# First unit's q split moved to GpSimd beside k on VectorE, paired exps and maxima in units 4 and 7, and new step places for every unit

## The chip, the core and the metric

The kernel runs on one core of one Trainium2 chip. The metric is the device time of one execution in microseconds; the kernel before has a median of 864.01 us over 3 runs (863.93 to 864.89).

## The reference

The input is x of shape [4, 512, 128]. Three layers are applied, each to the layer norm of x and added back to it:

```
x = x + 0.5 * ffn(layernorm(x))
x = x + attn(layernorm(x))
x = x + 0.5 * ffn(layernorm(x))
```

`attn` projects the left 64 channels to q, k and v of 16 heads with 4 channels each, takes a softmax over all 512 keys and multiplies by Wo. `ffn` holds an attention of its own (16 heads of 8 channels, rope on q and k, softmax over the 512 tokens of a batch), an RMS norm, then a shared SwiGLU MLP and 8 experts in 2 groups of which a router picks 2 for each token, and a second RMS norm:

```
shared = swiglu(flat @ W_shared_in) @ W_shared_out
h = swiglu(flat @ W1_shared)
routed = sum over e of (h @ W2_experts[e]) * w[:, e:e + 1]
out = rmsnorm(x + shared + routed)
```

## The kernel before, in words

The work is 12 units, one for each layer and batch: units 0 to 3 and 8 to 11 are ffn units, units 4 to 7 attention units. A unit has three phases. **Prep** takes the layer norm, projects q, k and v, and splits q and k into three bfloat16 parts each (h, m, l: a cast, the rest, a cast, the rest), which go to memory (qk_parts) and come back spread over partitions as q_aug and k_aug. **Scores** are computed twice, in 64 tiles of 128 x 512 each time: `max_scores` (L757 on PE, L972 on VectorE) finds each query's maximum, and `exp_scores` (L791 or L779 on PE, L1153 on ScalarE) computes the scores transposed, with the negated maximum as three more rows of q_aug, and takes exp. `weigh_v` (L818 or L807) multiplies four exp tiles by v. **Post** does the output projection, norm, router, MLP (`mlp_up` L867, `shared_out` L874, `expert` L882) and the final add.

The maxima go in 2 or 4 pieces a unit: `max_parts` on GpSimd splits a piece (L1257 to L1265), `max_rows` turns it on PE (L765), ScalarE copies it to maxT (L1145), and SP sends it through memory: L678 writes max_parts_rows, L684 to L694 read it back into q_aug. PE waits for that load ahead of the piece's first exp.

The order is one list of steps, made by `plan()` and walked by every engine; each takes the steps that have work for it and runs them in that order. Time is counted in places, 64 to a unit: while unit t takes its exps, unit t+1 takes its maxima, unit t-1 its post steps and unit t+2 its prep steps. The tables PREP..., POST... and MAX_LATE say at which place a step stands. Every step that needs PSUM takes one of 7 banks (`mlp_up` two): `Banks.take` gives the bank whose `free_at` is lowest and adds the step's HOLD, in tenths of a place. HOLD is a guess made when the program is written; on the chip a step waits on a semaphore until its bank's reader is done, whatever the table said.

In an attention unit a head's score product has 36 rows (39 with the maxima), and heads lie in two halves of the PE array: rows from 0 or from 64 (`half_of`, `first_row`). In an ffn unit it has 72 (75) rows and there is one half.

Unit 0 is special, since nothing runs beside it. VectorE, not GpSimd, makes both of its splits (VECTOR_SPLITS), through one set of buffers (rope_c, rope_s, qf). Its q_aug and k_aug are loaded in four pieces of four heads, q on SP's queue, k on ScalarE's. PE's first maximum waits for piece 0 of both, and SP's loads of later weights (`late_load`, L668) wait until all pieces have landed. The order of its q loads is set by these lines:

```
if qk == 0:
    if u + i == 1 and i:
        k_stored(queue)
```

Of the kernel before, what the change touches and what calls it, by code (L numbers as in the profile page):

```python
# [28 lines left out]
ALU = mybir.AluOpType  # L29
# [24 lines left out]
VECTOR_SPLITS = {0}  # L54
LAST = UNITS - 1
VECTOR_EXPERTS = {LAST, LAST + 1}
# [15 lines left out]
def is_ffn(u):  # L72
    return u // B != 1
# [106 lines left out]
class Banks:  # L180
# [10 lines left out]
    def take(self, name, u, place):  # L191
# [12 lines left out]
        for i, _, _, then in uses:  # L204
# [4 lines left out]
PREP_FIRST = {"norm_stats": [1], "norm_apply": [6], "x_transpose": [12], "qk_project": [13, 29],  # L209
              "qk_split": [27, 33], "v_project": [28], "stack": [29, 35]}  # L210
PREP = {"norm_stats": [0], "norm_apply": [10], "x_transpose": [13], "qk_project": [23, 35], "qk_split": [30, 47],
        "v_project": [31], "stack": [41, 55]}
PREP_SECOND = {"norm_stats": [22], "norm_apply": [26], "x_transpose": [51], "qk_project": [54, 64],
               "qk_split": [62, 73], "v_project": [65], "stack": [65, 78]}
PREP_THIRD = {"norm_stats": [15], "norm_apply": [18], "x_transpose": [22], "qk_project": [25, 34],
              "qk_split": [29, 53], "v_project": [26], "stack": [41, 68]}
PREP_ATTN = {"norm_stats": [7], "norm_apply": [11], "x_transpose": [15], "qk_project": [18, 35],
             "qk_split": [28, 35], "v_project": [18], "stack": [33, 37]}
PREP_THIRD_ATTN = {"norm_stats": [6], "norm_apply": [10], "x_transpose": [13], "qk_project": [17, 37],
                   "qk_split": [25, 37], "v_project": [16], "stack": [40, 47]}  # L220
PREP_LAST_ATTN = {"norm_stats": [7], "norm_apply": [12], "x_transpose": [15], "qk_project": [18, 36],
                  "qk_split": [35, 62], "v_project": [19], "stack": [38, 64]}

POST = {"heads_out": [4, 4], "heads_transpose": [8], "out_project": [10], "rms_stats": [12, 60], "rms_apply1": [16],
        "x1_transpose": [19], "logits": [24], "mlp_up": [26, 27, 34, 34], "router": [28, 31, 35, 37, 38, 39, 39, 44],
# [1191 lines left out]
```

## Time and profile before

| | |
|---|---|
| median of 3 runs | 864.01 us |
| the profiled execution | 863.97 us, of which the span is 862.2 us |
| PE busy | 810.3 us (94%) |
| VectorE busy | 672.4 us (78%) |
| ScalarE busy | 498.6 us (58%) |
| GpSimd busy | 349.9 us (41%) |
| mean granted PE clock | 0.976 of full |

PE's busy time is the time in which at least one matmul runs, so two that run at once count once. The first maximum's matmul starts at 30.09 us, the first exp's at 46.31 us, unit 11's last exp ends at 829.0 us.

### The profile page before, as it was taken

What the parts mean: (1) busy time and instruction counts of PE and PEld (TensorE: products, weight loads), DVE (VectorE), ACT (ScalarE), POOL (GpSimd) and SP (SyncE); (2) the same over time, 40 slices, a digit from 0 to 9 for tenths busy, and PEclk for the clock granted to TensorE, in tenths of its full rate; (3) what the DMA queues carried; (4) which work ended last, traced back from release to release, by engine and by line L of the source; (5) the groups of instructions that cost most, each with busy time, mean ns of one, the idle gap of its engine ahead of it and who ended that gap; (6) DMA issues with size and microseconds to landing.
All of it is one profiled execution on the core that took longest, in us unless ns stands there. A gap on an engine that the chain in (4) does not pass through costs nothing.

```text
span 862.2 us, 13324 instructions
## 1 busy us (share of the span) xinstructions
PE 810.3 (94%) x4362; PEld 305.2 (35%) x4362; DVE 672.4 (78%) x1311; ACT 498.6 (58%) x1063; POOL 349.9 (41%) x766
## 2 busy tenths in 40 slices
PE   3589999999999999999998999999999999999995
PEld 2122334434333333333322223233344344345453
DVE  5786998778759767876989998899986688683356
ACT  1045775456537636753787777767764475377441
POOL 2163425462543354254333434325143813443453
PEclk9587999999999999999999999999999999999999
DMA  3453311120100010001011130403102200000000
GB/s 109 139 148 90 88 61 47 31 73 3 47 32 1 22 58 3 2 21 59 3 40 40 45 109 22 128 8 94 60 15 62 76 15 2 2 14 3 1 13 13
DMA packets 25048, 38.81 MB, mean 45 GB/s; under 512 B 6596, under 2 KB 22212, under 8 KB 23372
## 3 DMA queue, kind: packets, MB, share of 16 engines
q1 hardware_dynamic: 23873, 36.25, 14.6%
q10 hardware_dynamic: 1107, 1.72, 0.6%
q8 instruction: 35, 0.57, 0.3%
q14 instruction: 33, 0.27, 0.1%
HBM read 28.01 MB, written 9.50 MB: 44 GB/s over the span
## 4 chain that ended last, share of the span: by engine, by line
PE 71%; DVE 14%; POOL 5%; ACT 4%; issue 4%; DMA 3%; ACTq 0%; POOLq 0%; DVEq 0%
PE ps_out L818 16%; PE ps L757 13%; PE ps L791 12%; PE ps L882 11%; DVE maxes L972 9%; PE ps L867 6%; PE ps L737 2%; ACT probs L1153 2%; PE ps_out L807 2%; PE ps L779 2%; PE ps L874 2%; PE ps L744 1%; PE ps L845 1%; DVE src L1052 1%; DMA max_parts_rows<-maxT 1%
## 5 line engine op out<-in xcount | busy, mean ns | idle before, releaser
L1153 ACT ACTIVATE probs<-ps 128x512 f32<-128x512 f32 x768 | 416.8, 596 | 256.1 <-PE ps L791 233.0
L972 DVE TENSOR_REDUCE maxes<-ps 128x1 f32<-128x512 f32 x768 | 481.1, 681 | 67.8 <-PE ps L757 66.1
L757 PE MATMUL ps<-k_aug,q_aug 72*128 72x512 bf16 (+1 forms) x768 | 259.0, 392 | 17.7 <-DMA k_aug<-qk_parts 14.8
L791 PE MATMUL ps<-q_aug,k_aug 75*128 75x512 bf16 (+1 forms) x704 | 243.6, 385 | 6.1 <-DMA q_aug<-max_parts_rows 3.1
L818 PE MATMUL ps_out<-probs,v_aug 128*18 128x512 f32 x1408 | 187.1, 604 | 4.4 <-ACT probs L1153 3.1
L757 PEld LDWEIGHTS ps<-k_aug,q_aug 72*128 72x128 bf16 (+1 forms) x768 | 66.0, 98 | 190.9 <-issue 140.7
L882 PE MATMUL ps<-w,hidden 128*128 128x512 f32 x256 | 118.4, 596 | 1.0 <-DVE hidden L1029 1.0
L791 PEld LDWEIGHTS ps<-q_aug,k_aug 75*128 75x128 bf16 (+1 forms) x704 | 61.5, 97 | 136.3 <-issue 78.9
L1065 DVE TENSOR_TENSOR prod<-ps,gate 128x512 f32<-128x512 f32 x56 | 38.7, 691 | 58.8 <-PE ps L882 51.3
L1257 POOL TENSOR_SCALAR max_parts<-maxes 128x16 bf16<-128x16 f32 (+1 forms) x38 | 10.3, 271 | 151.1 <-DVE maxes L972 151.1
L1347 POOL TENSOR_TENSOR prod<-prod 128x512 f32<-128x512 f32 x28 | 35.5, 1268 | 73.3 <-DVE prod L1065 43.5
L882 PEld LDWEIGHTS ps<-w,hidden 128*128 128x128 f32 x256 | 47.1, 190 | 45.6 <-issue 42.3
L867 PE MATMUL ps<-x1T,w_in 128*128 128x512 f32 (+1 forms) x144 | 60.3, 549 | 0.2 <-ACT probs L1153 0.2
L818 PEld LDWEIGHTS ps_out<-probs,v_aug 128*18 128x18 f32 x1408 | 23.7, 96 | 70.2 <-ACT probs L1153 35.3
L1029 DVE SCALAR_TENSOR_TENSOR hidden<-hidden,ps 128x512 f32<-128x512 f32 (+1 forms) x36 | 22.6, 628 | 21.4 <-ACT hidden L1207 21.0
L867 PEld LDWEIGHTS ps<-x1T,w_in 128*128 128x128 f32 x144 | 26.1, 190 | 19.8 <-issue 16.3
L1239 POOL TENSOR_SCALAR var_eps<-mean_var 128x4 f32<-128x4 f32 x12 | 2.8, 233 | 71.2 <-DVE mean_var L929 71.2
L1207 ACT ACTIVATE hidden<-ps 128x512 f32<-128x512 f32 (+1 forms) x36 | 19.7, 549 | 17.4 <-PE ps L867 17.2
L591 POOL TENSOR_TENSOR rope_c<-qf,parts 128x512 f32<-128x512 f32 (+1 forms) x22 | 25.4, 1156 | 1.8
L595 POOL TENSOR_TENSOR parts<-rope_c,parts 128x512 bf16<-128x512 f32 (+1 forms) x22 | 25.4, 1156 | 1.8
L1119 ACT ACTIVATE xT<-ps 128x512 f32<-128x512 f32 (+1 forms) x12 | 7.1, 593 | 31.0 <-PE ps L729 31.0
L575 POOL TENSOR_TENSOR rope_s<-rope_s,sinT 128x512 f32<-128x512 f32 x14 | 17.7, 1267 | 17.8 <-DVE rope_s L962 17.8
(127 smaller groups left out, 739.3 us busy)
## 6 DMA issues: line engine op xcount, KB each, us to landing
q_aug<-qk_parts SPq DMA_DIRECT2D x7, 1152.0 KB
k_aug<-qk_parts SPq DMA_DIRECT2D x21, 384.0 KB
qk_parts<-parts SPq DMA_DIRECT2D x45, 128.0 KB, 2.3
q_aug<-qk_parts SPq DMA_DIRECT2D x12, 288.0 KB
k_aug<-qk_parts SPq DMA_DIRECT2D x24, 96.0 KB
qk_parts<-parts SPq DMA_DIRECT2D x24, 64.0 KB, 2.0
k_aug<-qk_parts ACTq DMA_DIRECT2D x12, 96.0 KB
X<-in_x_dram SPq DMA_DIRECT2D x4, 256.0 KB, 4.2
```

Source lines behind the costliest of these rows:

```text
L591: seq(eng.tensor_tensor(rest[0:rows, :], q, h, ALU.subtract))
L595: eng.tensor_tensor(l, rest[0:rows, :], m, ALU.subtract).then_inc(part_done, 1)
L757: pe.matmul(bank(use[i]), q_aug[p0:p1, r, at, qt * 128:(qt + 1) * 128], k_aug[p0:p1, r, at, :], start=True, stop=True).then_inc(bank_full[ ...
L791: pe.matmul(bank(use[i]), k_aug[p0:p1, r, at, kt * 128:(kt + 1) * 128], q_aug[p0:p1, r, at, :], start=True, stop=True).then_inc(bank_full[ ...
L818: mm = pe.matmul(ps_out[COL * c:COL * c + 2 * VW, :], v_aug[:, r, kt, 4 * (g // 2) + c, x0:x0 + 2 * VW], probs[:, n % P_RING, c, :], start ...
L867: pe.matmul(bank(use[i])[:, cols], w_in[:, c // 2, c0:c0 + 128], x1T[:, cols], start=True, stop=True)\
L882: mm = pe.matmul(o, hidden[:, 2 + k, t * 128:(t + 1) * 128], w2[:, k, half * EPG:(half + 1) * EPG, :].rearrange("p e n -> p (e n)"), start ...
L972: dve.tensor_reduce(maxes[:, u % 2, qt, at:at + 1], full(use[0]), AX.X, ALU.max).then_inc(bank_free[use[0][0]], 1)
L1029: ins = dve.scalar_tensor_tensor(out=hidden[:, c, cols], in0=hidden[:, c, cols], scalar=1.0, in1=full(use[0])[:, cols], op0=ALU.add, op1=A ...
L1065: dve.tensor_tensor(prod[:, n % 2, half, :, :], o, gate[:, t, half * EPG:(half + 1) * EPG].unsqueeze(2) .to_broadcast([128, EPG, C]), ALU. ...
L1153: act.activation(probs[:, step % P_RING, c:c + exp_run(u), :], both(use), ACT.Exp, scale=scale)\
L1347: seq(pool.tensor_tensor(p[:, 0, :, :], p[:, 0, :, :], p[:, 1, :, :], ALU.add))
```

## The change

It does five things.

1. `VECTOR_SPLITS` holds (unit, q or k) pairs, with only (0, 1) in it: unit 0's k is split by VectorE, its q by GpSimd. VectorE still does rope for both (new function `rotate`, signalled by `first_rotated`). Unit 0's k uses slices of `hidden` as buffers, so neither waits for the other, and has a part semaphore of its own. PE projects k ahead of v.
2. Pieces 1 to 3 of unit 0's q_aug wait for piece 0 of q and of k to have landed, where they waited for k's parts to be stored.
3. In the stretches in which units 4 and 7 take their exps (`TOGETHER_UNITS`), exps stand at even places only, two by two, and maxima too.
4. Every unit has its own tables of places, and MAX_LATE is changed.
5. HOLD is changed for ten kinds of step, for instance qk_project 37 to 25, heads_transpose 41 to 32, expert 33 to 27, mlp_up 22 to 28, so nearly all steps take another bank.

The rows of maxima still go through memory, in as many pieces.

```
-VECTOR_SPLITS = {0}
+VECTOR_SPLITS = {(0, 1)}
+TOGETHER_UNITS = {4, 7}
...
-PREP_FIRST = {"norm_stats": [1], "norm_apply": [6], "x_transpose": [12], "qk_project": [13, 29],
+PREP_0 = {"norm_stats": [6], "norm_apply": [11], "x_transpose": [16], "qk_project": [25, 27], "qk_split": [25, 34],
...
-MAX_LATE = [39, 33, 23, 14, 16, 18, 22, 24, 25, 21, 15, 18, 14]
+MAX_LATE = [40, 33, 23, 18, 16, 17, 22, 24, 25, 21, 15, 15, 13]
...
-HOLD = {"x_transpose": 29, "qk_project": 37, "v_project": 32, "heads_transpose": 41, "out_project": 23,
+HOLD = {"x_transpose": 29, "qk_project": 25, "v_project": 20, "heads_transpose": 32, "out_project": 17,
...
-    if u and (is_ffn(u) != is_ffn(u - 1) or u in MAX_PAIRS):
+    if u and (is_ffn(u) != is_ffn(u - 1) or u - 1 in TOGETHER_UNITS or u in MAX_PAIRS):
         m += 1 - m % 2
-    return start + m * (end - start) // TILES
+    return together(start + m * (end - start) // TILES)
+
+def together(place):
+
+    return place - place % 2 if place // TILES in TOGETHER_UNITS else place
...
+        def rotated(u, qk):
+
+            if u == 0 and qk:
+                return hidden[:, 0, :], hidden[:, 1, :], hidden[:, 2, :]
+            return rope_c[:, :], rope_s[:, :], qf[:, :]
...
                 if qk == 0:
-                    if u + i == 1 and i:
-                        k_stored(queue)
+                    if u == 0 and i == 1:
+                        queue.wait_ge(first_loaded[0], 16 * FIRST_DMAS)
...
+                    if u == 0:
+                        released(dve, use[0])
+                        rotate(dve, seq, own_wait, u, qk).then_inc(first_rotated, 1)
-                elif name == "qk_split" and u in VECTOR_SPLITS:
+                elif name == "qk_split" and (u, args[0]) in VECTOR_SPLITS:
                     split(dve, seq, own_wait, u, *args)
```

**Where it moves instructions.** First, VectorE in unit 0's prep, from q's first rope product on. Before:

```order
L960 TENSOR_TENSOR rope_c<-ps,cosT 128x512
L962 STREAM_SHUFFLE rope_s<-ps 128x512
L575 TENSOR_TENSOR rope_s<-rope_s,sinT 128x512
L580 TENSOR_TENSOR qf<-rope_c,rope_s 128x512
L589 CAST parts<-qf 128x512
L591 TENSOR_TENSOR rope_c<-qf,parts 128x512
L593 CAST parts<-rope_c 128x512
L595 TENSOR_TENSOR parts<-rope_c,parts 128x512
L960 TENSOR_TENSOR rope_c<-ps,cosT 128x512
```

Now:

```order
L1005 TENSOR_TENSOR rope_c<-ps,cosT 128x512
L1007 STREAM_SHUFFLE rope_s<-ps 128x512
L609 TENSOR_TENSOR rope_s<-rope_s,sinT 128x512
L614 TENSOR_TENSOR qf<-rope_c,rope_s 128x512
L1005 TENSOR_TENSOR hidden<-ps,cosT 128x512
L1007 STREAM_SHUFFLE hidden<-ps 128x512
L609 TENSOR_TENSOR hidden<-hidden,sinT 128x512
L614 TENSOR_TENSOR hidden<-hidden 128x512
L633 CAST parts<-hidden 128x512
```

The four operations of q's split are gone from between q's rope and k's; they now stand on GpSimd.

Second, PE in the stretch of unit 4's exps, about a quarter in (L791 and L835 are exps, L757 and L801 maxima, L818 and L862 the product with v). Before:

```order
L737 MATMUL ps<-xT,awq 64x512
L791 MATMUL ps<-q_aug,k_aug 128x512
L757 MATMUL ps<-k_aug,q_aug 128x512
L791 MATMUL ps<-q_aug,k_aug 128x512
L757 MATMUL ps<-k_aug,q_aug 128x512
L852 MATMUL ps<-ident,src 128x128 x4
L791 MATMUL ps<-q_aug,k_aug 128x512
L757 MATMUL ps<-k_aug,q_aug 128x512
L791 MATMUL ps<-q_aug,k_aug 128x512
L765 MATMUL ps<-identb,max_parts 96x128
```

Now:

```order
L896 MATMUL ps<-ident,src 128x128 x4
L835 MATMUL ps<-q_aug,k_aug 128x512 x2
L801 MATMUL ps<-k_aug,q_aug 128x512 x2
L862 MATMUL ps_out<-probs,v_aug 18x512 x4
L835 MATMUL ps<-q_aug,k_aug 128x512 x2
L801 MATMUL ps<-k_aug,q_aug 128x512 x2
L902 MATMUL ps<-w_gate,x1T 128x10 x4
L781 MATMUL ps<-xT,awq 64x512
L835 MATMUL ps<-q_aug,k_aug 128x512 x2
```

Exps and maxima stand in twos, and the two of a pair lie in opposite halves. Counted over a stretch by `half_of`, disjoint pairs of score matmuls that are neighbours on PE and lie in opposite halves are 46 before and 62 now in unit 4's, 29 and 44 in unit 7's, 57 and 50 in unit 5's, 57 and 57 in unit 6's, 23 and 24 in unit 3's.

Third, PE from unit 11's last exps on, once the last products with v are near (L807 and L851). Before:

```order
L807 MATMUL ps_out<-probs,v_aug 18x256 x8
L874 MATMUL ps<-w_out,hidden 128x128 x4
L833 MATMUL ps<-ident,heads 128x128 x4
L882 MATMUL ps<-w,hidden 128x512 x4
L839 MATMUL ps<-ident,attn 128x128 x2
L845 MATMUL ps<-wo,attnT 128x128 x2
```

Now:

```order
L918 MATMUL ps<-w_out,hidden 128x128 x4
L851 MATMUL ps_out<-probs,v_aug 18x256 x8
L926 MATMUL ps<-w,hidden 128x512 x2
L877 MATMUL ps<-ident,heads 128x128 x4
L926 MATMUL ps<-w,hidden 128x512 x2
L883 MATMUL ps<-ident,attn 128x128 x2
```

The product of the shared MLP stands ahead of the last product with v, and the turning of the heads between two experts' halves.

## Rows read from the trace of the kernel before

**Rows 1.** The page: the span, and the busy time of each engine.

```profile
span 862.2 us, 13324 instructions
PE 810.3 (94%) x4362; PEld 305.2 (35%) x4362; DVE 672.4 (78%) x1311; ACT 498.6 (58%) x1063; POOL 349.9 (41%) x766
```

**Rows 2.** Windows: stretch, length, busy PE, PEld, DVE, ACT, POOL, clock, DMA share, GB/s.

```profile
0.00:30.10 30.10, 7.82 (x21) 4.55 (x22) 15.50 (x46) 3.10 (x6) 6.14 (x16) 0.82 0.45 126
30.10:46.30 16.20, 14.41 (x35) 4.73 (x35) 15.59 (x28) 0.87 (x2) 4.41 (x9) 0.61 0.32 101
46.30:109.70 63.40, 59.76 (x290) 19.16 (x290) 53.03 (x99) 37.38 (x73) 28.29 (x48) 0.89 0.40 110
...
341.30:414.00 72.70, 69.82 (x368) 23.68 (x368) 56.38 (x106) 43.13 (x97) 32.35 (x75) 1.00 0.08 25
414.00:461.10 47.10, 43.41 (x293) 12.47 (x293) 42.03 (x83) 37.44 (x77) 16.03 (x33) 1.00 0.07 20
461.10:508.40 47.30, 44.12 (x295) 12.64 (x295) 44.64 (x87) 36.76 (x74) 19.41 (x35) 1.00 0.23 63
508.40:560.20 51.80, 51.44 (x298) 14.24 (x297) 46.66 (x90) 37.23 (x74) 19.44 (x35) 1.00 0.28 84
...
829.00:862.20 33.20, 23.18 (x96) 12.84 (x96) 20.89 (x63) 5.00 (x21) 13.31 (x52) 0.95 0.06 17
```

**Rows 3.** Windows again: the first 12 us of unit 4's stretch.

```profile
341.30:353.30 12.00, 10.42 (x76) 3.77 (x76) 11.78 (x31) 7.98 (x17) 2.08 (x3) 1.00 0.00 0
```

**Rows 4.** The chain of waits, first 30 us: start, length, what.

```profile
14.74 0.44 DVE parts L589
...
17.12 0.63 DVE rope_c L960
...
20.40 3.00 DMA qk_parts<-parts
...
24.93 5.02 DMA k_aug<-qk_parts
```

**Rows 5.** Timeline of SP's queue: start, length, what.

```profile
19.37 7.71 SPq L624 DMA_DIRECT2D q_aug<-qk_parts  x4
38.15 0.36 SPq L668 DMA_DIRECT2D wo<-in_ffn_Wo_dram  x1
```

**Rows 6.** Groups by form, GpSimd: the split's two kinds of operation.

```profile
L591 POOL TENSOR_TENSOR rope_c<-qf,parts 128x512 f32<-128x512 f32 x14 | 16.2, 1158 | 1.1
L589 POOL CAST parts<-qf 128x512 bf16<-128x512 f32 x14 | 8.6, 611 | 0.9
```

**Rows 7.** Timelines at 127 and 281 us, then GpSimd's line as a group by form.

```profile
126.95 1.12 DVE L1002 SCALAR_TENSOR_TENSOR src<-src,rms,n 128x128 f32<-128x128 f32 x4
...
280.90 1.13 DVE L1002 SCALAR_TENSOR_TENSOR src<-src,rms,n 128x128 f32<-128x128 f32 x4
281.07 0.34 POOL L1257 TENSOR_SCALAR max_parts<-maxes 128x32 bf16<-128x32 f32 x1 [0.74 <-DVE maxes L972]
...
L1257 POOL TENSOR_SCALAR max_parts<-maxes 128x32 bf16<-128x32 f32 x10 | 3.0, 304 | 11.3 <-DVE maxes L972 11.2
```

**Rows 8.** PE's timeline in unit 5's stretch.

```profile
443.44 0.39 PE L757 MATMUL ps<-k_aug,q_aug 36*128 36x512 bf16 x1
443.44 0.60 PE L791 MATMUL ps<-q_aug,k_aug 39*128 39x512 bf16 x2
444.62 0.39 PE L757 MATMUL ps<-k_aug,q_aug 36*128 36x512 bf16 x1 [0.35 <-DVE maxes L972]
```

**Rows 9.** The chain of waits at 94 us: one score matmul of an ffn unit.

```profile
94.44 0.22 PE ps L757
```

**Rows 10.** The chain of waits: a piece of maxima through memory; the tail.

```profile
56.44 6.19 DMA max_parts_rows<-maxT
...
830.08 1.09 PE ps L874 x8
```

**Rows 11.** PE's timeline: the wait behind that piece.

```profile
64.34 0.61 PE L791 MATMUL ps<-q_aug,k_aug 75*128 75x512 bf16 x1 [2.87 <-DMA q_aug<-max_parts_rows]
```

More of the change, by code:

```diff
@@ L215 @@
[L215 to L225, printed above, removed]
-        "shared_out": [38], "expert": [41, 44, 45, 49, 53, 53, 53, 54], "rms_apply2": [64], "ffn_out": [67]}
@@ new lines @@
+POST_3 = {"heads_out": [3, 3], "heads_transpose": [6], "out_project": [7], "rms_stats": [12, 64], "rms_apply1": [15],
+          "x1_transpose": [19], "logits": [23], "mlp_up": [27, 29, 30, 34],
+          "router": [26, 28, 29, 43, 44, 44, 44, 46], "shared_out": [39], "expert": [44, 47, 47, 50, 51, 52, 54, 57],
+          "rms_apply2": [67], "ffn_out": [72]}
+POST_4 = {"heads_out": [4, 4], "heads_transpose": [7], "out_project": [15], "attn_out": [41]}
+POST_5 = {"heads_out": [4, 8], "heads_transpose": [11], "out_project": [20], "attn_out": [25]}
@@ new lines @@
+POST_6 = {"heads_out": [2, 2], "heads_transpose": [6], "out_project": [15], "attn_out": [25]}
+POST_7 = {"heads_out": [3, 3], "heads_transpose": [8], "out_project": [10], "attn_out": [25]}
+POST_8 = {"heads_out": [4, 6], "heads_transpose": [8], "out_project": [10], "rms_stats": [11, 68],
+          "rms_apply1": [15], "x1_transpose": [19], "logits": [25], "mlp_up": [22, 32, 37, 38],
+          "router": [35, 36, 40, 40, 42, 42, 44, 44], "shared_out": [42], "expert": [45, 47, 51, 53, 57, 59, 59, 64],
+          "rms_apply2": [73], "ffn_out": [89]}
@@ new lines @@
+POST_11 = {"heads_out": [40], "heads_transpose": [41], "out_project": [43], "rms_stats": [46], "rms_apply1": [50],
+           "x1_transpose": [51], "logits": [55], "mlp_up": [55, 58, 59, 60],
+           "router": [55, 55, 58, 60, 64, 64, 66, 68], "shared_out": [64], "expert": [66, 69, 75, 83]}
+POST_12 = {"heads_out": [4], "heads_transpose": [6], "out_project": [7], "rms_stats": [7], "rms_apply1": [14],
+           "x1_transpose": [25], "logits": [28], "mlp_up": [34, 42, 48, 58],
+           "router": [38, 38, 56, 65, 74, 76, 76, 102], "shared_out": [103], "expert": [104, 104, 108, 112]}
@@ L317, in plan @@
         if i % exp_run(i // TILES) == 0:
-            put(i, "exp_scores", i // TILES, i % TILES // 4, i % 4)
+            put(together(i), "exp_scores", i // TILES, i % TILES // 4, i % 4)
     for i in range(LATE):
@@ L1243, in _ @@
                     pool.tensor_tensor(rstd[:, :], var_eps[:, :], power[:, :], ALU.pow).then_inc(rstd_done, 1)
-                elif name == "qk_split" and u not in VECTOR_SPLITS:
+                elif name == "qk_split" and (u, args[0]) not in VECTOR_SPLITS:
                     split(pool, seq, own_wait, u, *args)
```

133 lines of the change are left out of this document (78 added, 55 removed).

## The prediction

> **What bounds the kernel now.** I read the page first. PE is busy for 810.3 of 862.2 us [rows 1], so 51.9 us are left in which it does nothing, and beyond them the change can only gain where it makes PE's own work shorter. The windows, one for each unit's exps, say where the idle time lies [rows 2]. Before the first exp, at 46.3 us, PE is idle for 30.10 - 7.82 + 16.20 - 14.41 = 24.1 us. In the stretches of units 0, 4, 5, 6 and 7 it is idle for 3.6, 2.9, 3.7, 3.2 and 0.4 us, and after the last exp for 10.0 us. That is 47.9 us; the six stretches not shown hold the other 4.0. So the kernel has a start bound by a chain, ffn stretches bound by PE, attention stretches (units 5 and 6) bound by VectorE, which works 42.03 of 47.10 and 44.64 of 47.30 us there with short gaps between its operations, and a tail bound by a chain again.
>
> The profiled execution took 863.97 us, 1.8 us more than its span, and the median of the runs is 864.01 us. I take the terms off 863.97.
>
> **Start.** The chain of waits [rows 4] runs through VectorE: q's split begins at 14.74 us, and only at 17.12 us does k's rope begin. k's first part is then stored (3.00 us) and k_aug's piece 0 loaded; the first maximum starts as it lands. With q's split on GpSimd, k's whole chain moves up by 17.12 - 14.74 = 2.38 us: **-2.4**. PE's projection of k ahead of v keeps k ready by then. q itself gets later. Its split on GpSimd costs 0.61 + 1.16 + 0.61 + 1.16 = 3.54 us [rows 6] with four short gaps, so it ends at about 18.6 us where VectorE ended at 17.1. q's piece 0 was issued at 19.37 us [rows 5], so now at about 20.9, which is no later than k's first load can be (23.4 before, 21.0 now). q's lateness is hidden by k's, and if k gained more, q would be late next.
>
> The new wait of q's pieces 1 to 3 keeps them off the DMA engines while piece 0 is under way. Before, SP's four q loads went out from 19.37 on [rows 5] and overlapped k's, whose last DMA of piece 0 took 5.02 us [rows 4]. No row shows that DMA alone. The nearest, the store of parts, takes 3.00 us, so the gain is between 0 and 2.0 us; a loss I exclude, as piece 0 waits for nothing new. The data moved are the same and k's own later pieces still follow on ScalarE's queue, so I take less than half: **-0.8**. Against it, SP has one more late load (five, not four) ahead of the first row of maxima. An issue takes 0.36 us here, and they begin once all pieces have landed, at 38.15 us [rows 5]; hidden if the pieces land early, up to +0.4 if not: **+0.2**. From the first maximum to the first exp VectorE is the bound (15.59 of 16.20 us [rows 2]), and that block just slides. Sum of the start: **-3.0**.
>
> **GpSimd beside VectorE.** Both now work in SBUF at once, which they hardly did. Where a VectorE operation with two SBUF inputs meets a GpSimd one, at 281 us, GpSimd's took 0.34 us where its group has a mean of 304 ns, and VectorE's four took 1.13 us from first to last, against 1.12 us for the same four alone at 126.95 us [rows 7]. By that row VectorE loses nothing and q's four operations some 0.04 to 0.1 us each, hidden. The Trainium skill ("SBUF — State Buffer", section "SBUF: two separate sides") has a harsher rule: the two engines share one pair of ports, whichever starts first holds it for its whole instruction, and the other stands still. This row shows no such stop of VectorE, but GpSimd's operations there are short. I keep the harsh reading as a rival.
>
> **Units 4 and 7.** Two score matmuls in opposite halves run at once: at 443.44 us a maximum and an exp start together [rows 8], where one score matmul alone takes 0.22 us of the chain [rows 9]. Each further pair of neighbours is worth 0.215 us of PE. In unit 4's stretch the order goes from 46 to 62 such pairs: 16 x 0.215 = 3.4 us. In its first 12 us VectorE is busy for 11.78 us and PE for 10.42 [rows 3], so there a shorter PE gains nothing; that is a sixth of the stretch: **-2.9**, bounds 0 and -3.4. In unit 7's the step is 29 to 44, 3.2 us of PE, but VectorE has 46.66 us of work there. At the share that it reaches in unit 6's stretch, 44.64 / 47.30 = 0.944, it needs 49.4 us, so no more than 2.4 of the 51.8 us can go: **-2.0**. Unit 5's stretch has 7 pairs fewer, 1.5 us more of PE against 3.7 us of idle time that covers it; I take **+0.2**, and 1.5 if that cover is not where the pairs are.
>
> **Tail.** After the last product with v PE does the shared product (1.09 us from 830.08 [rows 10]), then the heads, then four experts' products, before the turn of attn that the second half waits for. Now the shared product stands ahead of that product with v, where PE waits for the last exps anyway, and the turning of the heads stands between two experts. What follows on GpSimd and VectorE (router, then the experts' sums) keeps its order: **-1.0**, bounds 0 and -1.9 (the shared product and the head turn's wait).
>
> **All other places and banks.** No row prices a table. In the six stretches not shown all idle time is 4.0 us, and in unit 0's 3.6 us, of which 2.9 us is one wait for a piece of maxima [rows 11] whose store took 6.19 us behind large loads [rows 10]. The orders of SP around it are the same, so it stays. PE has the same matmuls. I take **0**, bounds -4 and, for waits on banks and rows that come late, +6 (two more waits of the 2.9 us kind).
>
> Sum: 863.97 - 3.0 - 2.9 - 2.0 + 0.2 - 1.0 = **855.3 us**, 1.0% less.
>
> **Rivals.**
> - *The pairs do not pay* (VectorE or ScalarE, which now get two tiles at once and then none, become the bound in units 4 and 7 as well). For it: VectorE is at 90% in unit 7's stretch. Against it: 78% in unit 4's. Without both terms 863.97 - 3.0 + 0.2 - 1.0 = 860.2 us.
> - *GpSimd and VectorE exclude each other in the start.* From 15.4 us GpSimd would hold the ports for what is left of its chain, about 0.5 + 0.61 + 1.16 = 2.3 us, and k's chain would lose that: the start is worth 0.7, and the time is 857.6 us. Against it stand [rows 7]. The rule of the Trainium skill named above is this case.
> - *More than I see*: the tables were also set so that VectorE's work leaves units 5 and 6, each idle on PE for over 3 us. Half of that back gives 851.9 us. VectorE's number of operations there is the same, so I give it little.
> - *Slower, by banks.* HOLD is cut for most steps (expert 33 to 27, heads_transpose 41 to 32), so `Banks.take` hands out banks sooner, and with two exps and two maxima at a time four of seven banks fill at once. PE runs in order: one bank still being read stops everything behind it, as at 444.62 us, 0.35 us for VectorE's reader [rows 8]. Some 25 more such waits (8.7 / 0.35) eat the gain; 40 of them, about one in five of the steps with a changed HOLD, give 855.3 + 14 = 869.3 us. Against it: in the PE-bound stretches before, such waits hardly occur at longer holds, and nothing says how much slack the holds had.
> - *No difference*: the change does what it says on every engine by its order, so only cancelling terms give this.
>
> **How the numbers follow.** The forecast and what lies near it get 0.53, the pairs that do not pay 0.15, the exclusion 0.10, more than I see 0.08, slower by banks 0.09, no difference 0.05. A difference of 0.2%, 1.7 us, is about what a measurement of this kernel can tell. Faster: 0.53 + 0.15 + 0.10 + 0.08 = 0.86; same 0.05; slower 0.09. The forecast's own bounds reach from 851 to 859, and the rivals at 860.2 and 857.6 are to be held as well; the open term of banks and rows makes me go up to 862.5 and down to 850.0. Outside are no change, slower, and a small part below.
>
> **What would show it.** k's first part stored from about 18.0 us; first maximum at about 26.9 and first exp at about 43.3 us (45.6 if the ports exclude); in the stretch of unit 4's exps PE busy for about 66.4 and a length near 69.8 us, in unit 7's a length near 49.8; a last exp to end distance of about 32. I am wrong if VectorE's k operations stretch beyond 0.70 us beside GpSimd, if the waits of score matmuls on VectorE or ScalarE grow by several us in total, or if PE has new waits of 2 us and more for rows of maxima with a low clock behind them.

## The result, and the profile after

The change takes 861.79 us (median of 20 runs, 856.47 to 864.25), the kernel before 864.02 us in the same sessions (20 runs, 861.68 to 868.72). The medians are 2.2 us apart, the means 3.9 us. The ratio is 0.9955, 95% interval 0.9937 to 0.9973: 3.9 us faster, between 2.3 and 5.4. I had forecast 8.7 us. The direction is right and the time lies in the range, but the gain is less than half of what I summed up. Ratios here and below leave out the slow runs, those more than 1.5% above the fastest of the same kernel.

The profiled execution took 856.58 us, which is 7.4 us less than the profiled execution of before, and far from its own kernel's median. The page of the change, its span and its engines, answers to [rows 1]:

```profile
span 854.4 us, 13324 instructions
PE 803.1 (94%) x4362; PEld 303.4 (36%) x4362; DVE 672.7 (79%) x1307; ACT 499.3 (58%) x1063; POOL 354.2 (41%) x770
```

The same windows as in [rows 2], with the edges where the change has the same events:

```profile
0.00:27.35 27.35, 7.60 (x20) 4.67 (x21) 14.79 (x42) 3.10 (x6) 10.33 (x20) 0.83 0.40 122
27.35:45.30 17.95, 15.44 (x43) 6.07 (x43) 17.33 (x30) 1.49 (x3) 6.59 (x11) 0.60 0.45 131
45.30:104.10 58.80, 55.85 (x283) 17.52 (x283) 50.91 (x96) 36.87 (x72) 20.82 (x41) 0.94 0.40 107
334.80:404.30 69.50, 66.87 (x367) 22.28 (x367) 54.72 (x105) 42.34 (x89) 30.86 (x73) 1.00 0.08 26
404.30:453.00 48.70, 44.83 (x293) 12.96 (x293) 43.16 (x90) 38.65 (x85) 18.23 (x37) 1.00 0.09 23
453.00:499.80 46.80, 44.50 (x297) 12.92 (x297) 44.33 (x79) 36.43 (x73) 18.37 (x34) 1.00 0.22 58
499.80:549.80 50.00, 48.27 (x298) 14.00 (x296) 47.15 (x94) 37.15 (x74) 17.17 (x33) 1.00 0.21 59
603.80:821.20 217.40, 215.87 (x1254) 95.44 (x1252) 148.83 (x281) 129.42 (x289) 90.19 (x221) 1.00 0.08 24
821.20:854.40 33.20, 22.51 (x88) 11.81 (x88) 19.96 (x60) 4.87 (x20) 12.62 (x49) 0.95 0.06 17
```

One row of before that was not shown yet, from unit 9's first exp to unit 11's last:

```profile
613.40:829.00 215.60, 214.09 (x1246) 94.86 (x1244) 147.07 (x279) 128.63 (x290) 89.45 (x218) 1.00 0.08 23
```

Read line by line against [rows 2]: the first maximum comes 2.75 us earlier (30.10 to 27.35), but the first exp's matmul only 1.0 us. Unit 0's stretch is 4.6 us shorter, at a mean clock of 0.94 for 0.89. Unit 4's is 3.2 us shorter and unit 7's 1.8 us; unit 5's is 1.6 us longer. From unit 9 to the last exp PE is busy 215.87 us for 214.09 and the stretch is 1.8 us longer. The tail is 33.20 us both times.

**The wait behind the second piece, and the clock after it.** PE's timeline answers to [rows 11] (before: 2.87 us of idle time at 64.34), then windows of the two stretches at the lower level, the change's and below it before's. The column behind GpSimd's is the granted clock:

```profile
61.58 0.39 PE L835 MATMUL ps<-q_aug,k_aug 75*128 75x512 bf16 x1 [2.31 <-DMA q_aug<-max_parts_rows]
```

```profile
62.60:66.00 3.40, 3.40 (x14) 0.62 (x13) 2.76 (x8) 1.26 (x3) 0.60 (x3) 0.50 0.45 72
```

```profile
63.70:73.90 10.20, 9.56 (x30) 1.91 (x30) 4.89 (x10) 3.58 (x6) 2.42 (x7) 0.50 0.46 135
```

After the same wait, TensorE is at 1.2 GHz of 2.4 for 3.4 us in one execution and for 10.2 us in the other. At half speed 6.8 us more are worth up to 3.4 us. So up to 3.4 of the 4.6 us of unit 0's stretch, and of the 7.4 us between the two profiled executions, are clock, not work. Without them the stretches add up to -1.0 (start), -1.2 (unit 0), -0.9 (units 1 to 3), -3.2 (unit 4), +1.6 (unit 5), -0.6 (unit 6), -1.8 (unit 7), +0.8 (unit 8) and +1.8 (units 9 to 11 and the tail): -4.5 us. That lies near the 3.9 us of the ratio, in part by luck: the first of these terms depends much on which execution of before is taken, as its second one shows below.

**The split beside GpSimd.** Timelines of VectorE and of GpSimd in the change. Here GpSimd splits q while VectorE makes rope and the first cast of k:

```profile
16.13 1.24 DVE L609 TENSOR_TENSOR hidden<-hidden,sinT 128x512 f32<-128x512 f32 x1
17.41 0.98 DVE L614 TENSOR_TENSOR hidden<-hidden 128x512 f32<-128x512 f32 x1
18.49 1.19 DVE L633 CAST parts<-hidden 128x512 bf16<-128x512 f32 x1
19.72 0.69 DVE L635 TENSOR_TENSOR hidden<-hidden,parts 128x512 f32<-128x512 f32 x1
```

```profile
14.98 0.61 POOL L633 CAST parts<-qf 128x512 bf16<-128x512 f32 x1 [8.05 <-DVE qf L614]
15.67 1.16 POOL L635 TENSOR_TENSOR rope_c<-qf,parts 128x512 f32<-128x512 f32 x1
16.89 0.95 POOL L637 CAST parts<-rope_c 128x512 bf16<-128x512 f32 x1
17.92 1.48 POOL L639 TENSOR_TENSOR parts<-rope_c,parts 128x512 bf16<-128x512 f32 x1
```

VectorE's three operations take 1.24, 0.98 and 1.19 us; the one at 19.72, after GpSimd has ended at 19.40, is back at 0.69. GpSimd's second pair takes 0.95 and 1.48 us for 0.61 and 1.16. k's first cast ends at 19.68 us; before, its store went out at 20.40 [rows 4]. That is 0.7 us won, not 2.4. The row at 16.13 fits a full stop: GpSimd's operation from 15.67 us ends at 16.83, at its usual 1.16 us, and VectorE's only at 17.37.

**SP in the start**, the queue's timeline, which answers to [rows 5]:

```profile
38.52 0.34 SPq L712 DMA_DIRECT2D wo<-in_ffn_Wo_dram  x1
...
41.25 0.71 SPq L722 DMA_DIRECT2D max_parts_rows<-maxT  x1
```

The first row of maxima is in maxT at 39.89 us (ScalarE's copy, 0.27 us from 39.62), 2.7 us before the kernel before has it (42.36 + 0.27). But the four pieces land at 38.52 us, no earlier than before (38.15), and five late loads stand between: the store goes out at 41.25 us, only 1.4 us earlier than before's, at 42.65.

### The profile page after: what moved, and what is told of

The parts are those of the page before. It is cut to its first block, busy times and chain, and to the rows that moved or that the text cites. A ratio compares the mean times of both kernels' runs of the same rounds, so it can differ in the third digit from the quotient of the medians.

```text
span 854.4 us, 13324 instructions
## 1 busy us (share of the span) xinstructions
PE 803.1 (94%) x4362; PEld 303.4 (36%) x4362; DVE 672.7 (79%) x1307; ACT 499.3 (58%) x1063; POOL 354.2 (41%) x770
## 4 chain that ended last, share of the span: by engine, by line
PE 56%; DVE 15%; POOL 5%; issue 3%; ACT 2%; DMA 1%; POOLq 0%; ACTq 0%; DVEq 0%
PE ps_out L862 13%; PE ps L926 10%; PE ps L801 10%; PE ps L835 9%; DVE maxes L1020 9%; PE ps L911 5%; PE ps L781 2%; ACT probs L1201 1%; PE ps L918 1%; PE ps L823 1%; DVE src L1100 1%; PE ps_out L851 1%; POOL prod L1395 1%; DVE attn L1036 1%; PE ps L788 1%
## 5 line engine op out<-in xcount | busy, mean ns | idle before, releaser
L801 PE MATMUL ps<-k_aug,q_aug 72*128 72x512 bf16 (+1 forms) x768 | 250.3, 390 | 14.8 <-DMA k_aug<-qk_parts 12.1
L835 PE MATMUL ps<-q_aug,k_aug 75*128 75x512 bf16 (+1 forms) x704 | 233.7, 384 | 8.0 <-DMA q_aug<-max_parts_rows 5.2
L862 PE MATMUL ps_out<-probs,v_aug 128*18 128x512 f32 x1408 | 186.3, 601 | 3.5 <-ACT probs L1201 2.1
L801 PEld LDWEIGHTS ps<-k_aug,q_aug 72*128 72x128 bf16 (+1 forms) x768 | 65.8, 98 | 175.4 <-issue 125.8
L835 PEld LDWEIGHTS ps<-q_aug,k_aug 75*128 75x128 bf16 (+1 forms) x704 | 59.7, 97 | 143.0 <-issue 83.4
L1113 DVE TENSOR_TENSOR prod<-ps,gate 128x512 f32<-128x512 f32 x56 | 38.7, 692 | 56.1 <-PE ps L926 44.3
L926 PEld LDWEIGHTS ps<-w,hidden 128*128 128x128 f32 x256 | 46.8, 190 | 45.9 <-issue 41.5
L862 PEld LDWEIGHTS ps_out<-probs,v_aug 128*18 128x18 f32 x1408 | 23.6, 96 | 71.2 <-issue 38.8
L1077 DVE SCALAR_TENSOR_TENSOR hidden<-hidden,ps 128x512 f32<-128x512 f32 (+1 forms) x36 | 22.6, 627 | 19.2 <-ACT hidden L1255 19.1
L1082 DVE SCALAR_TENSOR_TENSOR hidden<-hidden,ps 128x512 f32<-128x512 f32 (+1 forms) x36 | 22.6, 627 | 1.2
```

What stands on the lines that cost most here:

```text
L801: pe.matmul(bank(use[i]), q_aug[p0:p1, r, at, qt * 128:(qt + 1) * 128], k_aug[p0:p1, r, at, :], start=True, stop=True).then_inc(bank_full[ ...
L835: pe.matmul(bank(use[i]), k_aug[p0:p1, r, at, kt * 128:(kt + 1) * 128], q_aug[p0:p1, r, at, :], start=True, stop=True).then_inc(bank_full[ ...
L862: mm = pe.matmul(ps_out[COL * c:COL * c + 2 * VW, :], v_aug[:, r, kt, 4 * (g // 2) + c, x0:x0 + 2 * VW], probs[:, n % P_RING, c, :], start ...
L926: mm = pe.matmul(o, hidden[:, 2 + k, t * 128:(t + 1) * 128], w2[:, k, half * EPG:(half + 1) * EPG, :].rearrange("p e n -> p (e n)"), start ...
L1077: ins = dve.scalar_tensor_tensor(out=hidden[:, c, cols], in0=hidden[:, c, cols], scalar=1.0, in1=full(use[0])[:, cols], op0=ALU.add, op1=A ...
L1113: dve.tensor_tensor(prod[:, n % 2, half, :, :], o, gate[:, t, half * EPG:(half + 1) * EPG].unsqueeze(2) .to_broadcast([128, EPG, C]), ALU. ...
```

## The experiments

Each timed run was compared with runs of the kernel before on the same chip; intervals are 95%. Stretch lengths are from the profiled execution of each run, between the first exps of two units on ScalarE.

**The two kernels again.** No edit.

> The changed kernel once more, to see its spread. Theory A (two levels set by TensorE's clock): runs lie in two groups, near 857 and near 863 us, the lower group with a mean granted clock of 0.975 or more and the upper with 0.972 or less, as one step of low clock after the wait for the second piece of maxima is 3.4 us long in some runs and longer in others. Theory B (one level with noise): no gap between groups, and time and clock not tied.

Median 859.4 us (8 runs, 856.6 to 865.04), ratio 0.9947 (0.9918 to 0.9977). Five runs lie at 856.6 to 860.1 us and three at 863.6 to 865.0; the mean clocks are 0.973 to 0.978 below, save one of 0.967, and 0.970 above. So time and clock go together, but two clean levels are not shown: in the 20 runs above the gap is 1.2 us, and the run on its upper edge, 861.66 us, had a clock of 0.978.

> The kernel before once more, with the clock of every run. Theory clock: its runs also differ by how long the clock stays low after the wait of 2.9 us at 61 us (10.2 us in the profiled run), so times near 862 go with a higher mean clock than times near 866. Rival: before has one level, and only the change has two.

Median 865.88 us (12 runs, 861.39 to 874.97), ratio 1.0004 (0.9971 to 1.0038). Here too time goes with the clock: 861.39 us at a mean of 0.977, 874.97 us at 0.960. The profiled execution is the one of 874.97 us. Its windows, 12 us in unit 4's stretch and the lower level behind them, and below them the same 12 us of the first profiled execution of before:

```profile
346.90:358.90 12.00, 10.61 (x76) 4.17 (x72) 11.57 (x31) 8.49 (x23) 2.48 (x4) 1.00 0.00 0
358.90:379.40 20.50, 20.50 (x66) 6.20 (x59) 9.65 (x19) 8.57 (x17) 5.91 (x28) 0.50 0.01 3
```

```profile
345.90:357.90 12.00, 10.61 (x76) 4.17 (x72) 11.59 (x30) 8.53 (x23) 2.48 (x4) 1.00 0.01 1
```

The same program, in a place where the first profiled execution showed full clock, runs at 1.2 GHz for 20.5 us, and unit 4's stretch is 81.9 us for 72.8. PE is busy for 10.61 of the 12 us ahead of it in both, so PE's work does not set them apart. The change, run again, shows such a stretch of 3.4 us there (357.0 to 360.4) and unit 4 at 71.1 us for 69.6. Its second and third pieces of maxima kept PE waiting for 2.02 and 2.44 us, and no lower clock followed either wait. In the stretches without a lower clock the executions of a kernel agree within 0.3 us: units 1 to 3 are 78.8, 76.7 and 75.2 us in both executions of the change.

The start does not repeat as well. In this execution of before the chain of waits has

```profile
25.03 6.69 DMA k_aug<-qk_parts
```

for 5.02 us in [rows 4]. The first maximum comes at 31.86 us and the first exp at 48.9 us on ScalarE, for 30.09 and 47.0; the run with the pairs on before, whose start is the same, has 31.68 and 48.7. In the executions of the change and of the runs that share its start, the first maximum comes at 27.0 to 27.5 us and the first exp at 45.4 to 46.3. So the change brings the first exp forward by 1.0 us in the pair of executions read above, and by 2.4 to 3.5 us against the two others of before.

**The start.** Four runs: q's split back on VectorE, the rows ahead of the late loads, the old gate of the pieces, and the next piece's wait.

```
-VECTOR_SPLITS = {(0, 1)}
+VECTOR_SPLITS = {(0, 0), (0, 1)}
```

> Unit 0's q split is put back on VectorE ahead of k's rope; all else of the change stays. Theory ports (GpSimd and VectorE stop each other): the GpSimd split saved k's chain only 0.7 us (first k part cast ended at 19.68 us, 20.37 before), so without it k's operations are back at 0.69 and 0.43 us each, the first maximum comes about 0.7 us later than 27.35 us, and the time is 0 to 0.8 us longer. Rival, as predicted (no exclusion): 2.4 us later.

Ratio 0.9957 (0.9933 to 0.9982). VectorE's timeline of this run, the same three operations on the same tiles with no split on GpSimd:

```profile
18.74 0.69 DVE L609 TENSOR_TENSOR hidden<-hidden,sinT 128x512 f32<-128x512 f32 x1
19.46 0.69 DVE L614 TENSOR_TENSOR hidden<-hidden 128x512 f32<-128x512 f32 x1
20.26 0.43 DVE L633 CAST parts<-hidden 128x512 bf16<-128x512 f32 x1
```

0.69, 0.69 and 0.43 us: the 1.6 us by which they are longer in the change come from GpSimd's work beside them. The cast ends at 20.69 us, 1.0 us later than in the change, and the first maximum (28.8 for 27.35 us) and the first exp (47.3 for 45.9) come 1.4 us later. On ScalarE's queue k's first load goes out 3.0 us after k's first store here (20.72 to 23.76), as in before, and 2.5 us after it in the change (19.71 to 22.19), so the split also shortens that store. So the q split on GpSimd is worth 1.4 us at the first exp. At k's first cast it is worth 1.0 us, and by my estimate from these rows 1.0 + 1.6 = 2.6 us without the stops. Between the kernels' medians those 1.4 us don't show: the interval overlaps the change's.

```
-LATE_LOADS = -14
+LATE_LOADS = -5
```

> SP sends unit 0's first piece of maxima ahead of all late loads (five of them stood ahead of it, 38.52 to 41.25 us in the changed kernel). Theory SP: the piece was ready in maxT at 39.9 us, so its store goes out at about 39.9 instead of 41.25, the first exp comes about 1.3 us earlier (44.6 instead of 45.94), and the time falls by about 1.3 us, ratio to the kernel before about 0.994. Rival: the late loads now run later and stand in the way of the second piece, whose wait (2.3 us) grows by what the first saved: no gain, ratio 0.9955.

Ratio 0.9912 (0.9886 to 0.9939), median 857.71 us. SP's queue:

```profile
39.76 0.65 SPq L722 DMA_DIRECT2D max_parts_rows<-maxT  x1
41.64 0.29 SPq L728 DMA_DIRECT2D q_aug<-max_parts_rows  x1
42.14 0.37 SPq L712 DMA_DIRECT2D wo<-in_ffn_Wo_dram  x1
```

The store goes out 1.5 us earlier and the first exp comes at 44.3 us for 45.9. This is what the late loads cost in the change. In this execution the second piece then waits for 3.94 us with 10.2 us at the lower level behind it, and unit 0's stretch is 62.5 us; the median of the runs shows the gain, this execution does not.

```
-                        queue.wait_ge(first_loaded[0], 16 * FIRST_DMAS)
+                        k_stored(queue)
```

> The change with the old condition on unit 0's q pieces 1 to 3 (k's parts stored). Theory gate: the new condition let piece 0 land 2.0 us sooner (first maximum 2.7 us earlier with a k part only 0.7 us earlier), so the first maximum goes from 27.35 to about 29.4 us. As the first exp is bound by SP's late loads after 38.5 us, the first exp moves by 0.6 us at most. Rival: the condition did nothing, first maximum stays at 27.4.

Ratio 0.9917 (0.9885 to 0.995). The first maximum comes at 28.0 us, so the new gate is worth 0.65 us there (I took 0.8). The first exp is at 45.9 us in both: the gate holds the other pieces back, SP's late loads begin no earlier, and the row waits for them. The gate in the change is worth nothing at the first exp.

```
-           "v_project": [61], "stack": [65, 79]}
+           "v_project": [61], "stack": [72, 79]}
```

> The change, with unit 1's q_aug load (1152 KB) sent by SP right behind unit 0's second piece of maxima instead of ahead of it. Theory contention: that piece's store waited 5.5 us on the DMA engines behind the load and the experts' weights; now it lands 2 to 3 us after its issue, PE's wait of 2.3 us at 59 us goes, and with it the stretch of low clock that follows it in most runs (3.4 to 10.2 us). Unit 0's stretch from 58.1 (one run) or 62.5 (others) to 55 to 56 us, time 3 to 6 us shorter than the change, ratio to the kernel before about 0.990. Rival: the experts' weights alone hold the piece up, wait and clock stay.

Ratio 1.000 (0.9973 to 1.0028). Unit 1's load of q_aug (1152 KB) now stands behind the second piece's row, and the wait of 2.31 us is gone: that row needs 1.9 us from its store to its load (57.94 to 59.83 us), for 5.6 in the change (54.33 to 59.88). PE's timeline, then a window:

```profile
84.29 0.61 PE L835 MATMUL ps<-q_aug,k_aug 75*128 75x512 bf16 x1 [2.60 <-DMA q_aug<-max_parts_rows]
```

```profile
84.10:94.30 10.20, 10.01 (x31) 2.57 (x31) 5.26 (x9) 4.33 (x8) 1.20 (x5) 0.50 0.15 40
```

The third piece now waits for 2.60 us, with 10.2 us at the lower level behind it. That wait is no effect of the edit: in the second execution of the change it was 2.44 us, and that row needed 7.1 us from its store to its load, for 6.1 us here. In this execution the clock also stays low from 19.3 to 67.1 us without a break, and unit 0's stretch is 69.2 us. The edit took away one of two waits and gained nothing; why the clock stayed low for so long in the start is not shown.

**The pairs.** In units 4 and 7 without them, on the kernel before alone, and in unit 7 alone.

```
-TOGETHER_UNITS = {4, 7}
+TOGETHER_UNITS = set()
```

> No pairing of exps and maxima in units 4 and 7; all tables of the change stay. Theory pairs pay: the stretches of units 4 and 7 are 69.6 and 50.0 us in the change, and go back to about 72.5 and 51.8, so the time is 4 to 5 us longer, ratio to the kernel before about 1.000. Rival (new places did it, not the pairs): under 1 us longer.

Ratio 1.0108 (1.0063 to 1.0154), median 872.19 us. Units 4, 5 and 7 take 85.7, 54.7 and 54.5 us for 69.6, 48.6 and 50.0, and two stretches of 20.5 and 13.7 us at the lower level lie in units 4 and 5. This execution, 883.86 us, is the slowest of the six runs. The new places without the pairs are much worse than before's. With the most that the clock can have cost (half of 20.5 and of 13.7) taken off, it is still +6 us in unit 4, where 42 pairs of score matmuls ran at once for 56 in the change, -0.8 in unit 5 and +4.5 in unit 7 (21 for 37). The pairs counted are disjoint ones that start within 0.1 us of each other. Two runs without the pairs at a mean clock of 0.978 took 871.43 and 871.89 us, two of the change at 0.978 in the same session 857.79 and 856.6 us: some 14 us that the clock's mean does not account for.

```
+TOGETHER_UNITS = {4, 7}
...
-    return start + m * (end - start) // TILES
+    return together(start + m * (end - start) // TILES)
...
-            put(i, "exp_scores", i // TILES, i % TILES // 4, i % 4)
+            put(together(i), "exp_scores", i // TILES, i % TILES // 4, i % 4)
```

> The kernel before with nothing but the pairing of exps and maxima in units 4 and 7. Theory pairs pay: unit 4's stretch from 72.7 to about 70, unit 7's from 51.8 to about 50, the time 4.5 us shorter, ratio 0.995. Rival (they pay only with the new places): ratio 0.999 or more.

On the kernel before; median 870.14 us, ratio 1.0039 (1.0002 to 1.0075). Unit 7's stretch is 0.8 us shorter, unit 5's is 49.0 us for 47.0, and unit 4's is 79.8 us with 20.5 us at the lower level, 2.1 us less than in the execution of before with the same 20.5 us (81.9). That sums to 0.9 us less. Still 7 of the 12 times are 870 us and more, all at a mean clock of 0.962 to 0.966. So the pairs alone don't pay in the median, and what eats their small gain is a clock that is low more often; why it is stays open.

```
-TOGETHER_UNITS = {4, 7}
+TOGETHER_UNITS = {7}
```

> The change with pairs in unit 7 alone (TOGETHER_UNITS = {7}). Theory that unit 5's 48.6 us (before 47.0) come from the pairs of exps beside which its maxima are taken in unit 4: unit 5's stretch falls back to 47.0 to 47.3, unit 4's rises by 6 to 16 us as without any pairs, unit 7 stays at 50.0. Rival: the new places of units 5 and 6 themselves cost it, and unit 5 stays at 48.6 or rises (54.7 was seen without any pairs); unit 7's stretch then tells whether unit 4's pairs matter to it.

Ratio 1.0035 (0.999 to 1.008). A window of unit 5's stretch:

```profile
419.00:468.00 49.00, 44.60 (x293) 12.85 (x292) 43.48 (x91) 38.62 (x85) 18.15 (x37) 1.00 0.08 23
```

Unit 5 stays at 48.9 us without unit 4's pairs: the theory that they make it long fell for the new places, though on before's places the pairs did make it longer (49.0 for 47.0). Unit 4 takes 79.5 us (6.8 of them at the lower level), so its pairs are worth some 6 us with the new places, while unit 7 stays at 50.0.

**Single tables.** Three runs with one part of the change as before, then one with four edits together.

```
-PREP_8 = {"norm_stats": [-5], ...
+PREP_8 = {"norm_stats": [0], ...
```

> The change, with unit 8's norm statistics (8 VectorE operations, 1.7 us) back at the start of unit 6's stretch instead of the end of unit 5's. Theory (VectorE bounds both): unit 5's stretch from 48.6 to about 47.0, unit 6's from 46.8 to about 47.5, in sum 0.5 to 1 us shorter. Rival: unit 5's stretch is longer for another reason, both stay within 0.3 us.

Ratio 0.9943 (0.9915 to 0.9971). Unit 5's stretch is 48.5 us for 48.6, unit 6's 47.4 for 46.8: this theory for unit 5 fell as well, and the early place of the statistics even gains 0.6 us in unit 6.

The ten values of `HOLD` as before:

```
-HOLD = {"x_transpose": 29, "qk_project": 25, "v_project": 20, "heads_transpose": 32, "out_project": 17,
+HOLD = {"x_transpose": 29, "qk_project": 37, "v_project": 32, "heads_transpose": 41, "out_project": 23,
```

> The change with the HOLD table of before, so that steps take the banks that the longer guesses give. Theory banks (the slower rival of the prediction): fewer waits of PE on VectorE and ScalarE, units 5, 8 and 11 shorter by 1 to 3 us, time 3 us shorter. Rival: banks do not matter, within 1 us of the change.

Ratio 0.9935 (0.9911 to 0.9959). From unit 1 to unit 9 no stretch differs by more than 0.4 us from the change's; unit 10's is 0.6 us longer. The intervals of the two ratios overlap, so the new `HOLD` neither costs nor brings anything that can be measured.

Units 8 to 11 as before (`POST_8` to `POST_12`, `PREP_11`, the last two of `MAX_LATE`):

```
-MAX_LATE = [40, 33, 23, 18, 16, 17, 22, 24, 25, 21, 15, 15, 13]
+MAX_LATE = [40, 33, 23, 18, 16, 17, 22, 24, 25, 21, 15, 18, 14]
```

> The change, with the places of before for post steps of units 8 to 12 and prep of unit 11 and the last two starts of maxima. Theory: from unit 9's first exp to the end the change takes 250.6 us (in its profiled run) where before took 248.8; the new places put work off to the last stretch, so this goes back to about 249, 1.8 us shorter. Rival: banks or the order ahead make it, and it stays at 250.6.

Ratio 0.9919 (0.9886 to 0.9953). From unit 9's first exp to the end it is 248.4 us, for 250.6 in the change and 248.7 before. The new tables of the last units cost 2.1 us. They can cost more: in five of the ten profiled executions with the new last tables the clock is also low for 6.8 us in the tail, which is then 34.8 to 35.0 us long. In the seven with the old ones it never is for more than 3.4 us there before the very end, and the tail is 33.2 to 33.3 us. The run with the rows first shows such a stretch, with PE busy in nearly all of it:

```profile
836.90:843.70 6.80, 6.60 (x18) 5.43 (x19) 3.21 (x11) 1.30 (x4) 4.25 (x20) 0.50 0.07 20
```


The rows first, the later place of unit 1's load, the statistics and the last tables together, with the `w2` loads put last among the late loads:

```
-            (w2[:, 0, :, :], w["ffn_W2_experts"][:, 0:128, :].rearrange("e p n -> p e n")),
-            (w2[:, 1, :, :], w["ffn_W2_experts"][:, 128:256, :].rearrange("e p n -> p e n")),
...
+        for i in range(2):
+            late.append((w2[:, i, :, :], w["ffn_W2_experts"][:, i * 128:(i + 1) * 128, :].rearrange("e p n -> p e n")))
```

> The change with the last three edits together, and with all late loads behind unit 0's first piece of maxima, the experts' weights last among them. If the parts add up: start 1.5 us less, the wait and low clock in unit 0's stretch gone (3 to 6 us), 0.7 us in units 5 and 6, 1.8 us in the tail, so 7 to 10 us less than the change: 850 to 855 us, ratio to the kernel before 0.985 to 0.989.

Median 860.37 us, ratio 0.9923 (0.9891 to 0.9954): a miss. PE's timeline says where it went, into a long wait for the third piece:

```profile
79.24 0.61 PE L833 MATMUL ps<-q_aug,k_aug 75*128 75x512 bf16 x1 [5.95 <-DMA q_aug<-max_parts_rows]
```

The third row needed 6.7 us from its store to its load, about as in the second execution of the change (7.1). The wait is longer because PE reached the piece 2.5 us earlier (73.3 us for 75.8) and the row was stored 1.5 us later (70.91 for 69.42).

**The two gains together**, rows first and the old last tables, with the new gate and (second, with the last pair of lines) with the old one:

```
-LATE_LOADS = -14
+LATE_LOADS = -5
...
-MAX_LATE = [40, 33, 23, 18, 16, 17, 22, 24, 25, 21, 15, 15, 13]
+MAX_LATE = [40, 33, 23, 18, 16, 17, 22, 24, 25, 21, 15, 18, 14]
...
-                        queue.wait_ge(first_loaded[0], 16 * FIRST_DMAS)
+                        k_stored(queue)
```

> The change with LATE_LOADS -5 (all rows of q_aug's first piece stored ahead of the five late loads) and with before's places and tables for units 8 to 11 and the last post steps: the two edits that each gained by themselves (858.3 and 857.2 us profiled, ratios 0.9912 and 0.9919 to the kernel before). Theory that the first gain is on the path of the start (first exp on ScalarE at 44.3 instead of 45.9) and the second on that of the tail (last 2 us), so that they add: exp 9 to the end 248.5 us, first exp 44.3, with unit 0's stretch 58 to 62, and a ratio of 0.989 (854 to 857 us). Rival: what is won at the start is lost in the clock after the wait for the second piece (unit 0's stretch 62 or more, 10 us at the lower level), ratio 0.992 as either alone.

> The same as the run with rows first and the old tail, with q's pieces 1 to 3 waiting for k's parts to be stored as before. Theory that the new gate is worth 0.7 us for the first maximum and nothing for the first exp: first exp 44.3, time the same as without the old gate, 854 to 857 us. Rival: with the rows ahead of the late loads the first exp hangs on the first maximum, and 0.7 us are lost (first exp 45.0).

Both have a median of 857.37 us; the ratios are 0.9929 (0.99 to 0.9957) and 0.9927 (0.9905 to 0.9948), against 0.9955 of the change. A window of the first of them, from unit 9's first exp to the last exp of all:

```profile
607.70:822.80 215.10, 214.00 (x1246) 94.76 (x1244) 146.43 (x278) 128.58 (x289) 89.18 (x218) 1.00 0.08 24
```

Up to the end of the span, 856.1 us, that makes 248.4 us, as expected. The first exp comes at 43.7 us with the new gate and at 45.1 us with the old one: with the rows ahead of the late loads the gate is worth something at the first exp, as the rival said. How much is unsure by half: the run with the rows first alone, whose start is the same as that of 43.7, had 44.3. But unit 0's stretch is 62.8 us with the new gate and 60.7 with the old (17.1 and 9.9 us of them at the lower level), and unit 1's first exp comes at 106.5 and 105.9 us, for 104.1 in the change's profiled execution. In these executions the clock takes back what the start wins. The gains did not add up: the ratio expected was 0.989. These versions are the best that I can name beside the rows alone (0.9912), the old gate alone (0.9917) and the old last tables alone (0.9919). The intervals of all five overlap with each other and with the change's own, so none is shown to be the fastest, or faster than the change.

## Why the prediction was right in direction and wrong in size

Of the 8.7 us that I summed up, the profiled executions show 4.5: 2.0 us are missing in the start, 1.4 in unit 5 and 2.8 from unit 9 on, and 1.9 came from places that I had put at nothing.

**Start, -3.0: measured -1.0, and -2.4 to -3.5 against the other executions of before.** How far the whole term is off depends on the execution of before; two steps inside it failed in any case. The first is "By that row VectorE loses nothing": I read it from GpSimd operations of 0.3 us [rows 7] and took 0 for operations of 0.6 to 1.2 us. The run with q's split on VectorE shows the three operations at 0.69, 0.69 and 0.43 us, beside GpSimd at 1.24, 0.98 and 1.19. The rule that I kept as a rival (the Trainium skill, "SBUF — State Buffer", section "SBUF: two separate sides": whoever holds the shared ports keeps them for its whole instruction) agrees with this trace, which also shows GpSimd's side of it, 0.95 and 1.48 us for 0.61 and 1.16. The rival had the mechanism, but not the size: it took 2.3 us lost of the 2.4 of k's chain, and k's first cast lost 1.7. That its 0.7 us for the whole start equals the 0.7 us won at that cast is chance. The store and load behind it then took 2.0 us less than before: 0.65 of that is the gate (I took 0.8), 0.5 is k's store, which is as long as before when q's split is on VectorE, and no run isolates the rest. The second step is "that block just slides": SP's late loads begin when the pieces have landed, which came no earlier, and they took 1.4 us of the 2.7 that the rows came earlier (1.6 at the first exp, by the run with the rows first). I had looked at one load more (+0.2), not at the landing that starts them all.

**Unit 4, -2.9: measured -3.2, and unit 7, -2.0: measured -1.8.** PE's busy time in unit 4's stretch fell by 69.82 - 66.87 = 2.95 us; in the trace 56 pairs of score matmuls ran at once for 43 before, and 13 x 0.215 = 2.8 us. In unit 7's it fell by 51.44 - 48.27 = 3.2 us with 37 pairs for 26 (2.4 us by the same price), and VectorE reached a share of 47.15 / 50.00 = 0.943, as taken. Both terms held in size, in part by luck. What I had not seen is that pairs and places hang together: the pairs on before's places brought 2.1 and 0.8 us, and 2.0 us came back in unit 5; the new places without pairs are at least 6 and 4.5 us slower.

**Unit 5, +0.2: measured +1.6.** The step that failed is "3.7 us of idle time that covers it". PE is busy 1.4 us more there (44.83 for 43.41), and its idle time stays (3.9 for 3.7 us). My own upper bound, 1.5, was near in number, but its reason is only half shown: in the trace 46 pairs ran at once for 49 before, and 3 x 0.215 is 0.6 us of the 1.4. With the new places the stretch is as long with pairs in unit 7 alone (48.9) and with the old statistics (48.5); with before's places and the pairs it is 49.0. So neither the pairs nor the statistics are needed for it, and which of the other places does it was not tried and stays open.

**Tail, -1.0: measured +1.8 from unit 9 on.** The chain of waits behind the last exp shows why nothing was gained there:

```profile
821.87 1.23 POOL X L1418
...
824.43 0.21 POOL gate L1386
...
826.21 0.37 DVE denom L1030
826.61 0.44 DVE attn L1036
827.04 0.04 issue
827.09 0.45 PE ps L883 x2
```

The shared product has left the tail, as the order said. But attn now stands on VectorE behind the sums of four experts, and these wait for the router's gate at 824.43 us, which stands on GpSimd behind a write of X of 1.23 us. PE turns attn at 827.09, 5.9 us after the last exp; before it was 834.88 - 829.0 = 5.9 us, with the shared product inside. Before, VectorE made attn at 832.04 us, ahead of such sums at 833.43. The step that failed is "What follows on GpSimd and VectorE (router, then the experts' sums) keeps its order". The gate comes 3.2 us after the last exp, for 4.2 before, but now attn waits for it and for the sums. And the eight matmuls that left the tail lie where PE is full: busy 215.87 us in 1254 matmuls for 214.09 in 1246 before, and the stretch is longer by the same 1.8 us. The eight themselves took 1.06 us; the other 0.7 is not accounted for. With the old tables it is 214.00 in 1246 again, and 215.1 us. In five of ten executions the lower clock in the tail comes on top, some 1.6 us.

**All other places and banks, 0: measured -1.9** (unit 0 without the clock's part, units 1 to 3, 6 and 8), within the bounds. The wait for the second piece stayed, as I had said. That the change is slowed by its banks is refuted by the run with the old `HOLD`. "The pairs do not pay" is refuted for the change, "more than I see" as well: unit 6 gave 0.6 us and unit 5 lost 1.6.

**One execution against another.** I set the sum against one profiled time. The profiled execution of the change, 856.58 us, lies 1.3 us from my 855.3, but its clock was high (0.980, for 0.976 in before's), which alone is worth up to 3.4 us: that nearness is luck. Of its 20 runs, 9 lie between 856.5 and 860.5 us, at a mean clock of 0.974 to 0.980, and 11 between 861.7 and 864.3, ten of them at 0.970 to 0.972. A mean clock lower by 0.007 over 860 us is 12 us more at half speed, up to 6 us of time. Why the change's runs lie at the lower mean in half the cases, and before's mostly at 0.974 to 0.979, is known in one part: the 6.8 us in the tail, around 838 us, were seen with the new last tables alone. The rest stays open: the other places are known from the profiles (behind the waits for the second and third piece, in the first third of unit 4), their frequency is not. At an equal mean clock the gain is larger than the ratio says: at 0.976 the change's runs took 858.3 to 859.7 us and seven of before, in the session of the change's second run, 862.5 to 864.7, some 5 us apart.

## What to carry to other kernels

Before moving work to GpSimd to run beside VectorE, look for a row in which operations of the same length overlap; short ones prove nothing, and of the 2.4 us that I summed up only 0.7 were left at k's first cast. Work that leaves a tail goes somewhere: ask whether PE is full there, and which engine's queue sets the tail once it is gone. And when something is to come earlier, read the whole queue that must carry it on: here it met five loads that started by another event. Take a second execution of the kernel before as well: here its start alone differed by 1.9 us.

## What the runs showed of the hardware

- The TensorE clock can be granted at 1.2 GHz in one execution and at 2.4 GHz in the next, at the same place of the same program, for 3.4, 6.8, 10.2, 13.7 or 20.5 us. It came in places with a wait of 1.3 to 6 us ahead of them, but not behind waits of 2.02 and 2.44 us in one execution. It also came 17 us into unit 4's stretch, where PE had been busy for 10.61 of 12 us and where the same 10.61 us were followed by full clock in another execution.
- A VectorE operation on two SBUF tiles of 128 x 512 fp32 took 1.24 us beside a GpSimd one for 0.69 alone, and a cast 1.19 for 0.43; in the same place GpSimd's cast took 0.95 for 0.61 and its subtraction 1.48 for 1.16.
- The same load of k_aug took 5.02 us in one execution of a program and 6.69 us in another.
